# Two changes to a graph layer's kernel: bf16 pairs in layer 1's product with one-source scores, and sixteen output tiles summed during the fetches

## What was changed

- The attention of a unit is kept as f32 and used as two bf16 numbers: its upper 16 bits, read in place as every second bf16 element, and the rest, written by a VectorE subtraction over the lower 16 bits. GpSimd splits XW in the same manner. The product is three bf16 matmuls in place of one in f32.
- The score is shifted by the smaller branch of the leaky ReLU, so that it is `max(rb + c, 0)` with one tensor source; the factor `exp(0.01 * row score)` is multiplied into Y when it leaves PSUM. Minimum and maximum of Y are taken by chunk there.
- The window scores are three one-source operations; the high halves are read in place.
- Sixteen output tiles, two to a bank, are summed during the fetches, six behind them. VectorE's reduction over the two parts becomes a second fused multiply-add; the last steps of both norms move to GpSimd.

```diff
-                V.scalar_tensor_tensor(z_of(u), rb[:, c0:c0 + w], c99[:, jt:jt + 1], rb01[:, c0:c0 + w],
-                                       ALU.add, ALU.max).then_inc(s_z1, 1)
+                V.tensor_scalar(z_of(u), rb[:, c0:c0 + w], c99[:, jt:jt + 1], 0.0, ALU.add, ALU.max).then_inc(s_z1, 1)
+            def attention_low(u):
+                high, lower = halves_of(u)
+                dv.wait_ge(s_att1, u + 1)
+                V.tensor_tensor(lower, z_of(u), high, ALU.subtract).then_inc(s_alo, 1)
...
                 for u in (2 * v, 2 * v + 1):
+                    if u >= 2:
+                        attention_low(u - 2)
                     if u + 2 < NU:
                         attention_scores(u + 2)
...
+        def halves_of(u):
+            both = z_of(u).bitcast(BF16).rearrange("p (n c) -> p n c", c=2)
+            return both[:, :, 1], both[:, :, 0]
...
-                    V.tensor_tensor(fw3, cb3[:, jt, :].unsqueeze(1).broadcast_to([P, WN, P]),
-                                    rsrt[:, bass.ds(where["base"], WN)].unsqueeze(2).broadcast_to([P, WN, P]),
-                                    ALU.add).then_inc(s_denz, 1)
-                    dv.wait_ge(s_denz, 2 * jt + 1)
-                    V.scalar_tensor_tensor(fw, fw, SLOPE, fw, ALU.mult, ALU.max).then_inc(s_denz, 1)
+                    for q in range(WN):
+                        V.tensor_scalar(den_w[:, s + q, :], cb3[:, jt, :], rsrt[:, q:T][:, bass.ds(where["base"], 1)],
+                                        r01[:, q:T][:, bass.ds(where["base"], 1)], ALU.add, ALU.max).then_inc(s_denz, 1)
...
-                    V.tensor_copy(den_b[:, s:s + WN, 0, :], fw3).then_inc(s_denb, 1)
-                    dv.wait_ge(s_denb, DENB * jt + 1)
-                    V.tensor_tensor(den_b[:, s:s + WN, 1, :], fw3, den_b[:, s:s + WN, 0, :],
-                                    ALU.subtract).then_inc(s_denb, DENB - 1)
+                    V.tensor_tensor(den_h[:, s:s + WN, :, 0], den_w[:, s:s + WN, :], den_h[:, s:s + WN, :, 1],
+                                    ALU.subtract).then_inc(s_denb, 1)
...
-                        pe.wait_ge(s_att1, u + 1)
-                        pe.wait_ge(s_AT[jt], 48)
-                        TE.matmul(PSALL[:, c, 0:CH[c][1]], XWs[:, jt, :], z_of(u),
-                                  start=(jt == 0), stop=(jt == T - 1)).then_inc(s_y, 1)
+                        high, lower = halves_of(u)
+                        pe.wait_ge(s_alo, u + 1)
+                        pe.wait_ge(s_xws, 3 * (jt + 1))
+                        for k, (part, att) in enumerate(((1, high), (1, lower), (0, high))):
+                            m = TE.matmul(PSALL[:, c, 0:CH[c][1]], XWh[:, jt, :, part], att,
+                                          start=(jt == 0 and k == 0), stop=(jt == T - 1 and k == 2))
+                        m.then_inc(s_y, 1)
...
+                dv.wait_ge(s_y, NU - NC + c + 1)
+                V.tensor_tensor(YT[:, c0:c0 + w], PSALL[:, c, 0:w], erb[:, c0:c0 + w], ALU.mult).then_inc(s_YTd, 1)
+                dv.wait_ge(s_YTd, c + 1)
+                own.step(V.tensor_reduce(ends[:, c:c + 1], YT[:, c0:c0 + w], AX.X, ALU.min))
+                own.step(V.tensor_reduce(ends[:, NC + c:NC + c + 1], YT[:, c0:c0 + w], AX.X, ALU.max))
...
-                for it in range(6):
+                for it in range(FIRST):
                     for jt in range(t0, t0 + nt):
-                        m = TE.matmul(PSALL[:, it, 0:2 * D], AT[:, jt, it * P:(it + 1) * P],
+                        m = TE.matmul(PSALL[:, it // 2, it % 2 * 256:it % 2 * 256 + 256], AT[:, jt, it * P:(it + 1) * P],
                                       xpY[:, jt, :, :].rearrange("p c d -> p (c d)"),
-                                      start=(jt == 0), stop=(jt == T - 1))
-                    if k == len(SL) - 1:
-                        m.then_inc(s_H, 1)
-            for it in range(6, T):
-                pe.wait_ge(s_tail1, 5 * (it - 6) + 1)
-                spread(it, it % 6, xpY, s_H, 12, 2)
+                                      start=False, stop=(jt == T - 1 and it % 2 == 1))
+                    if k == len(SL) - 1 and it % 2:
+                        m.then_inc(s_H, 2)
+            for it in range(FIRST, T):
+                pe.wait_ge(s_tail1, TAIL * (2 * (it - FIRST) + 1) + 2)
+                spread(it, it - FIRST, xpY, s_H, 12, 2)
...
-                V.tensor_reduce(h, PSALL[0:m, it % 6, 0:2 * D].rearrange("p (c d) -> p d c", c=2), AX.X,
-                                ALU.add).then_inc(s_tail1, 1)
-                dv.wait_ge(s_tail1, 5 * it + 1)
-                V.scalar_tensor_tensor(h, h, down_y[0:m, :], AO3[0:m, it, :], ALU.mult, ALU.add).then_inc(s_tail1, 1)
+                V.scalar_tensor_tensor(h, ps[:, 0:D], down_y[0:m, :], AO3[0:m, it, :], ALU.mult, ALU.add).then_inc(s_tail1, 1)
+                dv.wait_ge(s_tail1, TAIL * it + 1)
+                V.scalar_tensor_tensor(h, ps[:, D:2 * D], down_y[0:m, :], h, ALU.mult, ALU.add).then_inc(s_tail1, 1)
...
-                G.tensor_tensor(ln[0:m, s, 9:10], ln[0:m, s, 8:9], mhalf[0:m, :], ALU.pow).then_inc(s_rstd1, 1)
+                G.tensor_scalar(rstd, var, LN_EPS, None, ALU.add).then_inc(s_rstd1, 1)
+                gp.wait_ge(s_rstd1, 2 * it + 1)
+                G.tensor_tensor(rstd, rstd, mhalf[0:m, :], ALU.pow).then_inc(s_rstd1, 1)
+                gp.wait_ge(s_rstd1, 2 * it + 2)
+                G.tensor_scalar(h, h, mean, rstd, ALU.subtract, ALU.mult).then_inc(s_fin, 1)
```

More of the change, by code:

```diff
@@ L168, in adj_resnorm2_kernel @@
         cb3 = cb.rearrange("p (t j) -> p t j", t=T)
-        slots = [ring[:, 5, :], R1[:, rest:rest + RW]] + [AO[:, q * RW:(q + 1) * RW] for q in range(3)]
+        slots = [ring[:, 5, :], R1[:, rest:rest + RW], R1[:, rest + RW:rest + 2 * RW]] + [AO[:, q * RW:(q + 1) * RW] for q in range(3)]
         slots += [ring[:, q, :] for q in range(5)]
-        NZ, NL = 7, 3
+        NZ, NL = 8, 3
         tL, tZ = slots[0:NL], slots[NL:]
+        XWh = X[:, :].bitcast(BF16).rearrange("p (t d c) -> p t d c", t=T, c=2)
         YT = R1[:, 0:NP]
@@ L233, in adj_resnorm2_kernel @@
         s_denz, s_dene, s_denb = sem("s_denz"), sem("s_dene"), sem("s_denb")
[L234 to L238, removed]
+        s_num, s_ln, s_z1, s_sub, s_att1, s_alo, s_y, s_xws = (
+            sem(n) for n in ("s_num", "s_ln", "s_z1", "s_sub", "s_att1", "s_alo", "s_y", "s_xws"))
+        s_empty, s_emptymm, s_rbm, s_erb, s_c99, s_winset = (
+            sem(n) for n in ("s_empty", "s_emptymm", "s_rbm", "s_erb", "s_c99", "s_winset"))
+        s_YTd, s_orow, s_YTT, s_Y3d, s_Y3a, s_yp = (
+            sem(n) for n in ("s_YTd", "s_orow", "s_YTT", "s_Y3d", "s_Y3a", "s_yp"))
         s_H, s_tail1, s_rstd1, s_fin = sem("s_H"), sem("s_tail1"), sem("s_rstd1"), sem("s_fin")
@@ L252, in adj_resnorm2_kernel @@
         W_IN = 16 * len(SMALL)
-        TAIL = 5
+        TAIL = 4
         behind = {}
@@ L278, in adj_resnorm2_kernel, with moments, pair_of @@
         LAG = 2
+        FIRST = 16
+        def moments(it):
+            at = 12 + 3 * (it % 4)
+            return ln[0:rows_of(it), at:at + 1], ln[0:rows_of(it), at + 1:at + 2], ln[0:rows_of(it), at + 2:at + 3]
+        def pair_of(it):
+            return (it | 1) + 1 if it < FIRST else it + 1
         block = ctx.enter_context(nc.Block())
@@ L299, in _ @@
             q(x1d.rearrange("(t p) d -> p t d", p=P), AO3).then_inc(s_x1d, 16)
+            sp.wait_ge(s_Y3a, 3)
+            q(Yv[:, 0:12, :], Y3[:, 0:12, :]).then_inc(s_Yd, 16)
+            sp.wait_ge(s_Y3a, 4)
             sp.wait_ge(s_Y3d, 2)
[L301 to L304, removed]
             q(Yv[:, 12:T, :], Y3[:, 12:T, :]).then_inc(s_Yd, 16)
@@ L389, in _ @@
                 m, s = rows_of(it), it % 2
-                gp.wait_ge(s_tail, TAIL * it + 5)
-                G.tensor_tensor(ln[0:m, s, 9:10], ln[0:m, s, 8:9], mhalf[0:m, :], ALU.pow).then_inc(s_rstd, 1)
+                mean, var, rstd = moments(it)
+                gp.wait_ge(s_tail, TAIL * it + 4)
+                G.tensor_scalar(rstd, var, LN_EPS, None, ALU.add).then_inc(s_rstd, 1)
+                gp.wait_ge(s_rstd, 2 * it + 1)
+                G.tensor_tensor(rstd, rstd, mhalf[0:m, :], ALU.pow).then_inc(s_rstd, 1)
+                gp.wait_ge(s_ao, 12)
+                if it == T - 1:
+                    G.memset(AO3[:, it, :], 0.0).then_inc(s_x1, 1)
+                    gp.wait_ge(s_x1, T)
+                gp.wait_ge(s_rstd, 2 * it + 2)
+                G.tensor_scalar(AO3[0:m, it, :], hc[0:m, s, :], mean, rstd, ALU.subtract, ALU.mult).then_inc(s_x1, 1)
                 if it == 6:
@@ L419, in _ @@
                                      ).then_inc(s_AT[t], 16)
+            gp.wait_ge(s_ohl[1], T)
+            gp.wait_ge(s_perm[1], 2)
+            for t in range(T):
+                gp.wait_ge(s_AT[t], 48)
+                if t:
+                    gp.wait_ge(s_xws, 3 * t)
+                G.tensor_copy(iota[:, :], XWs[:, t, :]).then_inc(s_xws, 1)
```

(123 more changed lines are left out.)

68 lines of the change are left out of this document (20 added, 48 removed).

## The computation

```python
def _L1_gnn_ref(X, A, W, a):
    XW = jnp.matmul(X, W)
    f = W.shape[1]
    s_col = jnp.matmul(XW, a[0, :f])
    s_row = jnp.matmul(XW, a[0, f:])
    Z1 = jax.nn.leaky_relu(s_row[:, None] + s_col[None, :], negative_slope=0.01)
    den = jnp.exp(Z1)
    num = jnp.matmul(A, den)
    att = jnp.where(num != 0, den / jnp.where(num != 0, num, 1.0), 0.0)
    H = jnp.matmul(A, jnp.matmul(att, XW))
    return H

x = _layernorm(x + _L0_gnn_ref(t, x, adj, alpha, beta), axis=-1)
x = _layernorm(x + _L1_gnn_ref(x, adj, W, a), axis=-1)
```

## Baseline

| | before |
|---|---|
| time, median of 3 | 852.26 us |
| the profiled execution: time, span | 851.84 us, 850.1 us |
| busy: TensorE, VectorE, ScalarE, GpSimd | 710.7, 649.7, 448.9, 281.8 us |
| granted TensorE clock, mean | 0.925 of full speed |
| 600 to 752 us: TensorE, VectorE, ScalarE busy of 152 us | 150.11, 114.89, 100.41 us |
| 752 to 773 us (Y transposed, stored, first fetches): TensorE, VectorE | 4.18, 12.09 us of 21 |
| 773 to 802 us (the fetches): TensorE, GpSimd; granted clock | 19.90, 14.30 us of 29; 0.81 |
| 802 to 850 us (output tiles): TensorE, VectorE, GpSimd | 38.36, 33.28, 12.12 us of 48 |

### Profiler output for the unedited kernel

The page is one execution under the profiler, slowest core; times in us unless marked ns, Lnnn a source line. Parts: engine busy times, 40 slices in busy tenths (PEclk is TensorE's granted clock), DMA queues, the critical chain, the costliest instruction groups (busy, mean ns, idle before and its releaser), DMA issues.

```text
span 850.1 us, 13449 instructions
## 1 busy us (share of the span) xinstructions
PE 710.7 (84%) x4380; PEld 385.4 (45%) x4380; DVE 649.7 (76%) x1428; ACT 448.9 (53%) x705; POOL 281.8 (33%) x294
## 2 busy tenths in 40 slices
PE   5599999999978988535799859999999999954795
PEld 5243343343356877523345324444444444423584
DVE  3599999999976899979375737776777778861484
ACT  2488888888830356773002536665666666730000
POOL 5378888777831211106400640000000000007231
PEclk9999999999958999855799989999999999987898
DMA  9944436950000000027900110000000000023010
GB/s 208 212 78 79 86 66 160 411 215 1 1 5 1 20 19 14 14 75 265 417 38 1 34 34 1 2 1 0 1 2 1 0 2 1 0 72 121 23 38 20
DMA packets 24552, 58.22 MB, mean 68 GB/s; under 512 B 2634, under 2 KB 13918, under 8 KB 24478
## 3 DMA queue, kind: packets, MB, share of 16 engines
q0 software_dynamic: 7744, 33.39, 15.4%
q1 hardware_dynamic: 16734, 23.92, 7.9%
HBM read 51.59 MB, written 20.96 MB: 85 GB/s over the span
## 4 chain that ended last, share of the span: by engine, by line
PE 54%; DVE 27%; issue 11%; ACT 2%; DMA 2%; another core or an unknown queue 1%; POOL 1%; DVEq 0%; POOLq 0%; ACTq 0%; SPq 0%
PE PSALL L1492 13%; PE PSALL L1478 12%; PE PSALL L1298 7%; PE PSALL L1411 6%; DVE ring L724 6%; DVE R L733 6%; PE PSALL L1471 3%; PE PSALL L1226 2%; PE PSALL L1516 2%; PE PSALL L1278 2%; DVE R L845 2%; DVE XN L845 1%; PE PSALL L1354 1%; PE PSALL L1482 1%
## 5 line engine op out<-in xcount | busy, mean ns | idle before, releaser
L369 POOL TENSOR_TENSOR R<-R,ring 128x452 f32<-128x452 f32 (+1 forms) x126 | 151.8, 1206 | 33.0 <-ACT ring L462 31.4
L733 DVE SCALAR_TENSOR_TENSOR R<-ring,R 128x452 bf16<-128x452 f32 (+1 forms) x132 | 134.6, 1021 | 0.0
L1478 PE MATMUL PSALL<-AT,R 128*128 x516 | 121.1, 364 | 3.9 <-issue 1.2
L1278 PE MATMUL PSALL<-R,AO 128*128 128x452 bf16 (+2 forms) x396 | 100.0, 362 | 15.6 <-DVE R L733 14.6
L462 ACT ACTIVATE ring<-ring,sm 128x452 f32<-128x452 f32 (+1 forms) x132 | 88.4, 670 | 27.9 <-DVE ring L724 21.1
L1226 PE MATMUL PSALL<-XN 128*128 128x452 f16 (+2 forms) x396 | 98.7, 360 | 4.6 <-issue 4.2
L1298 PE MATMUL PSALL<-R,AT 128*128 128x256 f16 (+1 forms) x836 | 100.5, 282 | 0.0
L470 ACT ACTIVATE R<-ring,sm 128x452 bf16<-128x452 f32 (+1 forms) x132 | 88.6, 671 | 4.3
L1298 PEld LDWEIGHTS PSALL<-R,AT 128*128 128x128 bf16 (+1 forms) x836 | 83.0, 101 | 12.0 <-issue 0.2
L1492 PE MATMUL PSALL<-ring,X 128*128 128x452 f32 (+1 forms) x188 | 84.8, 567 | 0.0
L423 POOL MEMSET R<- 128x108 f32 x1 | 0.2, 189 | 251.5 <-PE PSALL L1492 251.5
(11 more groups left out here) (247 smaller groups left out, 1091.9 us busy)
## 6 DMA issues: line engine op xcount, KB each, us to landing
AT<-in_adjT POOLq DMA_DIRECT2D x22, 677.0 KB
ATd<-AT SPq DMA_DIRECT2D x2, 7447.0 KB, 31.0
XWd<-ring SPq DMA_DIRECT2D x11, 128.0 KB, 1.8
x1d<-AO SPq DMA_DIRECT2D x1, 1408.0 KB, 5.9
out<-ring SPq DMA_DIRECT2D x21, 64.0 KB, 1.5
Yd<-R SPq DMA_DIRECT2D x1, 768.0 KB, 3.7
Yd<-R SPq DMA_DIRECT2D x1, 640.0 KB, 4.1
AT<-ATd,idx POOLq DMA_INDIRECT x22
```

The costliest lines, as they stand in the source:

```text
L369: i = G.tensor_tensor(ES_, ES_, z, ALU.add)
L733: V.scalar_tensor_tensor(F[0:rows, RW:RW + w], z, 1.0, F[0:rows, 0:w], ALU.subtract, ALU.subtract).then_inc(s_low, 1)
L1278: m = TE.matmul(PSALL[:, c, 0:w], half_[0:rows, jt, :], F[0:rows, o:o + w], start=(jt == 0 and k == 0), stop=(jt == T - 1 and k == 2))
L1478: TE.matmul(PSALL[:, b, 0:w], d, AT[:, bass.ds(k, 1), c0:c0 + w].rearrange("p o j -> p (o j)"), start=False, stop=False)
```

## Expected

TensorE was taken to set the attention loop's pace, with VectorE and GpSimd setting the end: 852 - 25 (loop) + 3 (store of Y) - 6 (end) = 824, with small losses 826 us, range 808 to 843.

## Timing with the edit

Slower: a run takes 3.1% more time than it did.

The changed kernel takes 877.99 us (median of 9 runs) against 851.62 us (10 runs of the kernel before, measured with them): ratio 1.0309, 95% interval 1.0291 to 1.0328. It is 26 us slower.

The account below looks back on a forecast made before the run.

Parts of the forecast that it names:

- The end was forecast 6 us shorter: Stretch after the last fetch: TensorE ends some 12 us sooner, VectorE and GpSimd then set the end, leaving about 6 us.
- The loop should gain about 25 us: Layer 1's attention loop, 66 pairs: 0.53 us a pair, 35 us in all, leave TensorE; 10 us taken back.
- VectorE's share, taken back as 10 us: Attention loop: the new subtraction stands between the two that ScalarE's exponentials wait for, so logarithms start later, costing 10 us.
- the 0.5 forecast: Attention loop: VectorE's work was to rise from 2.62 to about 3.1 us a pair.
- The estimate of 0.3 us for a one-source score: Attention loop, VectorE: a one-source score over 452 columns was to take 0.3 us; a two-source score took 0.68.
- the sum: Whole kernel: 852 - 25 + 3 - 6 = 824 us, made 826 by small losses.
- Sixteen tiles end TensorE some 12 us sooner: Kernel's end: sixteen output tiles summed during the fetches were to end TensorE some 12 us sooner.
- GpSimd's three dependent operations set the end: After TensorE's earlier end: VectorE, 1.2 us a tile, and GpSimd's three operations set the end, leaving about 6 us.
- The store of Y some 3 us later: Behind the attention loop: the per-chunk product and its two reductions on VectorE delay the store by some 3 us.
- The strongest way to slower that I named: Attention loop: half-rate reads of interleaved bf16 halves add 48 us, about 895 in all; slower at all had chance 0.06.

## Afterwards

### Why the prediction was wrong

**The main cause of the 26 us** is that the change made everything behind TensorE wait and then run in series on a slower engine. Sixteen output tiles become ready together, between 827 and 833 us, and GpSimd then needs 1.76 us for each of 22 tiles, so the norm ends 19.6 us after TensorE's last matmul instead of 2.6. That is 17.0 of the 24.9 us between the two profiled executions. With the sixteen tiles undone alone, GpSimd's norm kept, the kernel took 860.4 us instead of 878.0; with the sixteen kept and only the norm's last operation back on VectorE it took 868.6.

Against the forecast the larger miss is the loop: 25 us of gain were forecast from its first matmul to its last, and 9.8 us of loss were measured, 35 us apart. The end was forecast 6 us shorter and came out 17.4 us longer, 23 us apart.

**"The loop should gain about 25 us": the premise failed.** I took the period of 3.80 us as TensorE's own work because TensorE was busy nearly all the time and the chain of waits ran through it. What paced the loop was a ring: two logarithms of ScalarE (1.16 us), the set-up of TensorE's loop over the window tiles, whose bounds are read at run time and which begins only after the second logarithm (0.62 us), the window matmuls (1.95 us) and the hand-over to the next logarithm (0.2 us). The product with XW lay in the ring's hole. I had seen that the second logarithm ends 1.25 us after the product begins, but not the 0.62 us behind it, so 1.21 us of product in place of 1.62 moved nothing: the median period was 3.86 us before and 3.89 after. The same leg stands in the timeline of the kernel before: there the second logarithm ends at 640.97 us, and the window's first weight load starts at 641.55.

```profile
640.34 0.63 ACT L589 ACTIVATE ring<-PSALL,sm 128x452 f32<-128x452 f32 x1
...
641.55 0.64 PEld L1478 LDWEIGHTS PSALL<-AT,R 128*128 x4
```

Over some 50 pairs of each kernel the median of this leg is 0.58 us before, 0.60 after, and 0.14 with the window loop written out as two tiles. TensorE's own sequence before (product 1.62 us, block matmuls 0.39, window 1.75) is 3.76 of the 3.86 us, so it hid a ring that was about as long, and shortening the product only opened a hole on TensorE. No run took the window loop out of the kernel before: there the ring is read from the trace alone. In the changed kernel it is shown by runs. With the low half of the product and its subtraction left out as well, the period stayed at 3.84 us; with the window loop written out it fell to 3.38, and the kernel took 847.2 us (up to 3 of it from a window tile left out).

**VectorE's share, taken back as 10 us,** was no cost here: with 42 us of subtractions gone from a 160 us stretch, the loop went no faster. As work it was sized about right: from 600 to 752 us VectorE was busy 130.9 us, and 114.9 before, which is 0.43 us a pair against the 0.5 forecast. It is the next limit: without the window loop VectorE is busy 145.7 of 150 us. The estimate of 0.3 us for a one-source score was low; it is 0.46. The Trainium skill, page "VectorE: DVE Perf Modes", section "The perf-mode tier table", puts the f32 `tensor_scalar` in its 2x tier (1227 ns at 2048 elements) and the f32 `tensor_tensor` in its 1x tier (2293 ns). Here the score at 452 elements went from 0.68 us, as a fused two-source operation that the table does not list, to 0.46, a ratio of about 1.5: the direction agrees, the factor is not reached at this size.

**A cost left out of the sum:** splitting XW into its bf16 halves on GpSimd. It comes after the 22 fetches of XW, and TensorE waited 20.3 us for the first tile. With the splits put between the fetches the kernel took 855.5 us, 22.5 less. The loop stretch as a whole lost only 9.8 us against before, as the kernel before also stood still there: its third and fourth products started at 497.7 and 508.0 us, 10 us apart instead of 3.9. That stall goes as well when the splits stand between the fetches: the stretch is then 269.3 us against 281.3 before, so 22.5 us is more than the change had added here, and what is gained is the stall, not the pairs.

**"Sixteen tiles end TensorE some 12 us sooner": they did not, 0 us.** The forecast took for granted that TensorE can use the time of the fetches. From the first fetch of Y to the last matmul it is 78.0 us and was 77.6. During the fetches TensorE got 70 matmuls done and no more, the kernel before 75. With the fetches cut to the first slice, TensorE ran the 352 matmuls through in 40.6 us and the kernel took 863.7 us. The kernel before showed the same stretch, as "issue" in the chain from 785.9 to 793.3 us; I passed over it.

**GpSimd's three dependent operations set the end, as forecast, but of TensorE's 12 us they were to leave a gain of 6 us:** wrong sign, the end came out 17.4 us longer. I had 0.58 us for the power from the profile and took the other two as short; the 128x128 operation takes 0.80 us on GpSimd and took 0.34 on VectorE. The Trainium skill, page "GPSIMD Engine Reference", section "Elementwise — side-by-side cycle accounting", measures GpSimd 1.96 times slower than VectorE for a two-source f32 addition of 2048 elements; here a one-source operation of 128 elements is 2.4 times slower.

**The store of Y some 3 us later, by the per-chunk product and its reductions:** right, 3.9.

**Not foreseen:** the loop begins 6.6 us sooner. That is where layer 0's norm left VectorE, but no run isolates it. The strongest way to slower that I named, interleaved halves read at half rate, did not occur: six strided matmuls took 1.37 us, the last of them 0.36, so they are spaced 0.20 us; eight whose moving data are contiguous, in the kernel without the window loop, took 1.69 us, spaced 0.19.

### What to carry to other kernels

A busy engine on the chain of waits need not be the only one that sets the pace: look for a second chain of the same length, a ring through other engines, sum its legs, and count the time in which a sequencer sets up a loop after a wait as one of them. Before work is bunched so that many pieces become ready together, add up what each piece still needs behind it, on the engine that will do it, and let that run in series. An engine that issues gathers is not free until the gathers are issued; order its other work between them.

### What the runs showed that I had not expected

- While GpSimd issues fetches back to back, TensorE first got 57 matmuls done at 0.14 us each and then only 13 in 12 us, on a grid of about 0.70 us, with no wait of the program; without the later fetches all ran at 0.115 us each. By what path the fetches do this is not shown.
- A register-bounded loop of two rounds costs TensorE about 0.5 us a pair over the same matmuls written out (3.89 against 3.38 us), though VectorE is the limit then; the set-up, 0.62 us, stands directly behind a semaphore.
- While GpSimd was splitting XW (510 to 530 us), VectorE's one-source scores took 0.50 to 0.61 us and the added subtractions 0.75 to 0.89, against about 0.44 and 0.66 later. No run isolates this. Two rows of the changed kernel's timeline:

```profile
517.59 0.60 DVE L1135 TENSOR_SCALAR AO<-R,st 128x452 f32<-128x452 f32 x1
...
521.13 0.89 DVE L1141 TENSOR_TENSOR ring<-ring 128x452 bf16<-128x452 f32 x1
```
